# Two of the four copies of h of each chunk are issued from SyncE's queue

## The diff under test

The four copies are made by a helper that takes the queue. ScalarE issues the first and the third (b = 0, 2). SyncE issues the second and the fourth (b = 1, 3) of chunk c-1 ahead of its stores of chunk c, after waits of its own: for `h_direct` of chunk c-1, and until the old contents of `h` have been used. The copies of the last chunk follow after the loop.

```diff
+        def spread(queue, c, b):
+            rows = h_direct[b * P // V:(b + 1) * P // V, c % 2, :]
+            queue.dma_start(h[:, c % 2, b, :], rows.unsqueeze(1).broadcast_to([P // V, V, NC])
+                            ).then_inc(h_in[c % 2][b // 2], 16)
+
         @block.sync
         def _(sp):
...
             for c in range(CH):
+                if c >= 1:
+                    sp.wait_ge(h_ready, c)
+                    if c >= 3:
+                        sp.wait_ge(prod_ready, unit1(c - 3, U1 - 1) + 1)
+                    for b in range(1, HB, 2):
+                        spread(sp, c - 1, b)
                 sp.wait_ge(gathered[c % 2], GATHERED * (c // 2 + 1))
                 for r in range(PARTS):
...
+            sp.wait_ge(h_ready, CH)
+            sp.wait_ge(prod_ready, unit1(CH - 3, U1 - 1) + 1)
+            for b in range(1, HB, 2):
+                spread(sp, CH - 1, b)
             sp.wait_ge(y_ready, len(COLS))
...
-                for b in range(HB):
-                    rows = h_direct[b * P // V:(b + 1) * P // V, c % 2, :]
-                    act.dma_start(h[:, c % 2, b, :], rows.unsqueeze(1).broadcast_to([P // V, V, NC])
-                                  ).then_inc(h_in[c % 2][b // 2], 16)
+                for b in range(0, HB, 2):
+                    spread(act, c, b)
```

## The program it belongs to

```python
e = jnp.stack([tbl_0[ids[:, 0]], ..., tbl_38[ids[:, 38]]], axis=1)    # 512 x 39 x 16
x0 = e
z0 = jnp.einsum('bid,bjd->bdij', x0, x0).reshape(B, D, F0 * F0)
cur0 = jax.nn.relu(jnp.einsum('bdk,kl->bld', z0, W0))                 # 128 maps
next_h, direct0 = jnp.split(cur0, 2, axis=1)                          # 64 and 64
z1 = jnp.einsum('bid,bjd->bdij', x0, next_h).reshape(B, D, F0 * Fk)
cur1 = jax.nn.relu(jnp.einsum('bdk,kl->bld', z1, W1))
z = jnp.sum(jnp.concatenate([direct0, cur1], axis=1), axis=-1)
h = jnp.maximum(jnp.concatenate([z, dense_ctx], axis=1) @ W_top1 + b_top1, 0.0)
h = jnp.maximum(h @ W_top2 + b_top2, 0.0)
y = h @ W_top3
```

## Baseline

| what | before |
|---|---|
| time, median of 3 runs | 480.72 us (479.46 to 482.99) |
| profiled execution, its own time / span | 483.52 us / 481.4 us |
| PE busy | 410.8 us (85%) |
| POOL busy | 296.4 us (62%) |
| DVE busy | 291.8 us (61%) |
| ACT busy | 26.6 us (6%) |
| DVE waits for x before layer-0 products, all 18 | 102.9 us |
| chain that ended last: POOL, DMA, issue, PE, SyncE's queue | 41%, 22%, 15%, 11%, 9% |

### Profiler output for the unedited kernel

How to read it: one execution, slowest core, us unless ns; L and a number is a source line. 1 busy time by engine, 2 the same in 40 slices (tenths; PEclk the granted TensorE clock), 3 DMA queues, 4 the chain that set the end, 5 groups by cost and what they waited for, 6 DMA issues and landing times.

```text
span 481.4 us, 2826 instructions
## 1 busy us (share of the span) xinstructions
PE 410.8 (85%) x936; PEld 179.5 (37%) x936; DVE 291.8 (61%) x275; ACT 26.6 (6%) x47; POOL 296.4 (62%) x246
## 2 busy tenths in 40 slices
PE   0042896998989899979999898999798999989997
PEld 0021342443434343434444343434343434334444
DVE  1042583849577576847784957768484859388410
ACT  1000000000000000000000000000000000000112
POOL 5775786758785757867785777577776756300000
PEclk9996998899989899998999998999999999989999
DMA  8135353253525353542624352635453353414000
GB/s 281 17 112 98 112 95 114 40 142 52 127 63 99 112 98 110 95 116 30 179 40 127 65 122 71 117 91 100 111 96 112 58 151 55 113 46 81 1 0 0
DMA packets 26960, 43.92 MB, mean 91 GB/s; under 512 B 7825, under 2 KB 13025, under 8 KB 26818
## 3 DMA queue, kind: packets, MB, share of 16 engines
q10 hardware_dynamic: 10896, 18.77, 20.6%
q0 software_dynamic: 11520, 22.30, 17.2%
q1 hardware_dynamic: 4530, 2.68, 1.9%
HBM read 25.66 MB, written 1.28 MB: 56 GB/s over the span
## 4 chain that ended last, share of the span: by engine, by line
POOL 41%; DMA 22%; issue 15%; PE 11%; SPq 9%; DVE 0%; POOLq 0%; ACT 0%; DVEq 0%
POOL e L187 24%; POOL x L197 17%; DMA x_rows<-e 11%; DMA e<-table,rows_sb 10%; PE acc L239 6%; SPq L167 6%; SPq L172 3%; PE acc L260 2%; PE acc L227 2%; PE h_ps L250 2%; DMA x<-x_rows,index_sb 1%; DMA starts_sb<-table_starts 0%; PE acc L269 0%; DVE prod L378 0%; POOLq L73 0%
## 5 line engine op out<-in xcount | busy, mean ns | idle before, releaser
L239 PE MATMUL acc<-prod,w_sb 128*128 128x512 f32 x640 | 279.9, 596 | 8.5 <-DVE prod L395 8.5
L187 POOL DMA_INDIRECT e<-table,rows_sb x160 | 209.7, 1311 | 48.7 <-issue 48.2
L395 DVE TENSOR_TENSOR prod<-x,h 128x1024 f32<-128x1024 f32 x160 | 192.6, 1223 | 56.0 <-PE acc L239 26.7
L239 PEld LDWEIGHTS acc<-prod,w_sb 128*128 128x128 f32 x640 | 122.2, 191 | 163.3 <-issue 162.3
L227 PE MATMUL acc<-prod,w_sum 128*128 128x512 f32 x224 | 115.3, 673 | 59.4 <-DVE prod L378 59.4
L197 POOL DMA_INDIRECT x<-x_rows,index_sb x80 | 85.8, 1072 | 73.1 <-DMA x_rows<-e 53.6
L378 DVE TENSOR_TENSOR prod<-x 128x1024 f32<-128x1024 f32 x48 | 56.9, 1227 | 102.9 <-DMA x<-x_rows,index_sb 102.9
L227 PEld LDWEIGHTS acc<-prod,w_sum 128*128 128x128 f32 x224 | 47.0, 216 | 126.8 <-issue 118.0
L324 ACT ACTIVATE h_direct<-acc 128x512 f32<-128x512 f32 x16 | 9.6, 597 | 245.7 <-PE acc L227 245.7
L408 DVE TENSOR_REDUCE zin_b<-cur 128x32 f32<-128x512 f32 x16 | 10.9, 679 | 14.6 <-ACT cur L338 14.6
L338 ACT ACTIVATE cur<-acc 128x512 f32<-128x512 f32 x16 | 9.6, 597 | 172.6 <-PE acc L239 172.6
(11 more groups left out here) (12 smaller groups left out, 8.5 us busy)
## 6 DMA issues: line engine op xcount, KB each, us to landing
h<-h_direct ACTq DMA_DIRECT2D x64, 256.0 KB, 5.9
e<-table,rows_sb POOLq DMA_INDIRECT x160
w_sb<-w SPq DMA_DIRECT2D x1, 1280.0 KB, 9.0
x<-x_rows,index_sb POOLq DMA_INDIRECT x80, 3.6
x_rows<-e SPq DMA_DIRECT2D x48, 24.4 KB
wt_sb<-wt ACTq DMA_DIRECT2D x1, 512.0 KB, 8.3
x_rows<-e SPq DMA_DIRECT2D x32, 2.5 KB
w_ij<-w0a ACTq DMA_DIRECT2D x1, 448.0 KB, 3.8
```

Of the source, the lines that this page charges most:

```text
L187: pool.indirect_dma_start(out=e[:, c % 2, k * D:(k + 1) * D], out_offset=None, in_=table, in_offset=bass.IndirectOffsetOnAxis(ap=rows_sb[: ...
L239: ins = nc.tensor.matmul(acc1[c % 2][:, :], w1_sb[:, t, :], prod[:, u % RING, n, :], start=(t == 0), stop=(t == TILES1 - 1))
L395: nc.vector.tensor_tensor(prod[:, u % RING, :, :], x[:, c % XS, a, :].unsqueeze(1).broadcast_to([P, 2, NC]), h[:, c % 2, 2 * q:2 * q + 2, ...
```

## On the chip

The edit cost 4.4% of the run time.

The changed kernel takes 504.69 us (median of 4 runs, 498.76 to 507.2) beside 481.37 us for the kernel before (479.46 to 482.99): a ratio of 1.0445, with a 95% interval of 1.0343 to 1.0547. It is slower. Ratios leave out executions in a slower state, here the one of 507.2 us, so that they can differ from the quotient of the medians. The profiled execution of the changed kernel took 504.36 us, with a span of 502.6 us, 21.2 us more than before.

What follows compares the result with a forecast made beforehand. The prediction took a once-per-chunk ring, 15 turns of 26.2 us, as the bound. With copies to load at about 2.7 + 6.5 = 9.2 us, 15 turns sum to about 1.5 us less: 479 us, range 466 to 491.

Steps and rivals of the forecast that it cites:

- a ring of stores, load of x, layer-0 products, h_direct and copies: Dependency loop closing once per chunk, said to set TensorE's order: 15 turns of 26.2 us each.
- the second part of the turn: From the copies of h to the next load of x: from about 9.3 us to about 9.2 us every turn.
- The first term: SyncE's issue of its two copies before its stores: some 2.7 us, half of ScalarE's issue of about 5.4 us.
- The second: From the start of SyncE's stores to the load of x: 6.5 us, read from one turn (223.53 to 230.01).
- The starting point: Time from the copies to the next load of x in the kernel before: about 9.3 us.
- The early and the late turns: Turns with an early store lose about 4 us, those like 10.1 us gain about 0.9; about 1.5 us less over 15.
- The other part of the turn: From the load of x to the next copies: some 16.9 us (18.1 or 15.6), not touched by the change.
- The way to the other side: Queues share transfer capacity, SyncE held 5.4 us, copies to load say 10 us: about 490 us; slower by over 1%: 0.29.
- the whole 5.4 us: ScalarE's issue time for the four copies of h in a turn, about 5.4 us, which the change was to halve.
- The price of 490 us: Kernel time forecast if SyncE is held for 5.4 us and stores follow only then: about 490 us.
- That VectorE would not feel the copies: On VectorE, which runs ahead, the copies of h were said to be no longer a cost worth counting.

Runs made afterwards that it cites:

- the narrow copies: On the changed kernel, SyncE's two copies cut to 64 of 512 columns (32 KB), ScalarE issuing the other 448: 500.58 us, ratio 1.04.

## Looking back

### Why the prediction was wrong

The main cause is that SyncE's two copies of h, with the wait for h_direct that they need, stand ahead of the stores of e in its order. SyncE stores the gathered rows of e to DRAM, GpSimd loads x from there, and TensorE's layer-0 matmuls need x. The order makes the load of x late for every chunk, so that TensorE stands idle ahead of layer 0 in every one, and in 13 of 15 its layer-0 matmuls then take over 7.6 us at a lower granted clock, in place of 6.2 us (before: in 7). A turn here is one chunk, from the start of the copies of h to that of the next. The load of x came 11.0 to 11.6 us after the start of the copies in all 15 turns, where before it came 5.1 to 9.6 us after them in six turns and 10.1 to 12.5 us in nine; the six short turns, 24.0 us each, became turns of 27.5 us, and 6 x 3.5 = 21 us is what the span grew by (481.4 to 502.6 us). With the same split, but SyncE's copies and their wait behind the stores, the kernel took 478.5 us (466.21 to 480.33).

- What bounds the kernel: the prediction named a ring of stores, load of x, layer-0 products, h_direct and copies that closes once per chunk, at 26.2 us a turn. That was right; the turn after is 27.5 us, and 15 turns carry the loss.
- The step that failed is the sum for what the prediction called the second part of the turn, from the copies to the next load of x, "about 2.7 + 6.5 = 9.2 us": it measured 11.39 us on average. The first term was right: the stores start 2.77 us after the copies. The second, from the first store to the load, was mis-sized: 6.5 us was read from a turn whose store had started 1.45 us ahead of the copies, and behind the copies, in the same queue, the five stores took 7.29 us to issue and 1.33 us more until the load, 8.6 us. The kernel before had that price in its trace: in five turns its stores started 1.6 to 3.1 us after the copies, and they took 7.4 to 9.4 us until the load, 8.5 us on average, though the copies were in another queue.
- The starting point was off as well: that part was put at 9.3 us for the kernel before, as the turn less the mean of the other part in two turns, and measured 9.94 us over all 15.
- The early and the late turns were forecast to even out, with 4 us lost in an early one against 0.9 us gained in a turn of 10.1 us. A turn of 10.1 us gains nothing that way: its stores started 2.3 us after the copies and were held already (6.0 us for their issue), and the changed order puts the load at 11.4 us.
- The other part of the turn, from the load to the next copies, was said to be untouched. Its mean stayed (16.24 us before, 16.14 after), but by chance, as it is not a constant to add to. Where the load came earliest, 5.1 us after the copies, the part took 18.1 us, since TensorE was still busy with layer 1 and did not wait for x at all. Where x was late, TensorE stood idle, and its layer-0 matmuls then ran at the lower clock in 7 turns before and in 13 after. The added wait and the slower matmuls together are the loss on TensorE (2.68 - 1.95 = 0.73 us and 7.75 - 7.17 = 0.58 us a turn, some 20 us in 15 turns). With three matmuls of no use put into TensorE's gap the granted clock was 1.00 there and layer 0 took 6.25 us in the mean, the turn fell to 26.19 us, and the changed kernel took 482.83 us with x as late as without them. In the changed kernel the first 3.27 us behind a gap of 2.65 us ran at 0.56 of the full clock. The Trainium skill, page "TensorE: Matmul & The Clock Gate", section "HAM oscillation — how this bites in real kernels", tells of a loop whose every pass waits for a transfer and then starts at the lower clock. The trace agrees in 13 of the 15 turns; in the other two layer 0 took 6.25 us behind gaps of 2.63 and 2.54 us.
- The way to the other side was named, two queues sharing one transfer capacity, with SyncE held for the whole 5.4 us. That is not what happened: SyncE was through with its copies after 2.7 us, and its stores behind them were held. The price of 490 us was too low as well, for a part of 10 us from the copies to the load where it is 11.4.
- That VectorE would not feel the copies was nearly right: its waits for h grew from 19.6 to 31.9 us, and TensorE's waits for those products from 8.5 to 8.8 us.

How the lateness divides is known in part. The waits on h_direct alone, with all copies from ScalarE, cost 1.2% (489.18 us). Stores that start 3.5 us after the copies, in a queue of their own, cost 3.3% (499.2 us). Copies of an eighth of the bytes ahead of the stores, with the rest issued by ScalarE, cost 4.0% (500.58 us), and the whole change 4.45%. The full bytes ahead of the stores delay the load by 0.9 us, but lengthen the turn by only 0.23 us: the five loads of x then take 5.98 us in place of 6.51, as the first no longer runs beside a product of VectorE, and 13 turns in place of 15 have the lower clock. The intervals of the last three overlap, so that their order is not settled; that most of the loss comes with the uniformly late stores, and little with the bytes in their queue, is. In all three the stores start when most of the copies are under way, so that the late start as such and the copies in flight beside the stores are not told apart.

### What to carry to other kernels

Ask of a queue what its next entry feeds. Try a small transfer that closes the ring of the loop ahead of a bulk transfer whose data is needed later: here the two orders took 478.5 and 504.69 us. Read the price of such a transfer from a turn in which it really ran behind a bulk one. A mean turn can be a mix of short and long ones, and a change that moves every turn to the long kind costs their difference, though its own delay is small. A wait of TensorE can be paid twice, as here in the wait and in the clock behind it; look at the time of the matmuls after the gap.

### What the runs showed of the hardware

- The same gap of 2.23 us of TensorE in the kernel before was followed by 6.25 us of layer 0 in one turn and 7.94 us in another, so that the gap alone did not decide on the clock; what did was not found.
- An issue behind the copies is held for longer than its own work: the first store behind SyncE's two copies took 3.30 us to issue, and the third of the same kind, in the same turn, 0.37 us. In the changed kernel with three matmuls added in TensorE's gap, the three large stores of a turn in which they started 7.9 us after the copies took 1.13 us together.
- SyncE's issue of two copies took 2.74 us with 32 KB each and 2.65 us with 256 KB each, so that the bytes of its own copies did not set it; beside the latter, ScalarE issued two of 256 KB in 1.21 us.
- With the narrow copies, the 65 loads of x that GpSimd issued while VectorE was idle took 0.94 to 0.95 us each; the 15 beside a VectorE instruction took up to 1.69 us, the more the longer the two ran side by side (1.22 us for 0.41 us of it, 1.69 for 0.88).
